# A feed-forward layer with routed experts on one core: the shared experts' chunks moved in beside the normalisation, one rounding moved to ScalarE, the router's steps spread over chunks 6 to 12

### What does this kernel compute?

```python
def _layernorm(x, eps=1e-05):
    ...
x = x + attention(_layernorm(x), Wq, Wk, Wv, Wo, Wb)   # delta rule, then softmax over keys
x = x + ffn(_layernorm(x), ...)

def ffn(x, gate_w, w_gate, w_up, w_down, sw_gate, sw_up, sw_down, shared_gate_w):
    probs = softmax(einsum('bsh,eh->bse', x, gate_w))          # 8 experts
    top_w, top_i = top_k(probs, 2)
    top_w = top_w / sum(top_w)
    combine = einsum('bsk,bske->bse', top_w, one_hot(top_i, 8))
    g, u = x @ w_gate[e], x @ w_up[e]                          # 256 -> 176, each expert
    moe_out = sum over e of ((silu(g) * u) @ w_down[e]) * combine[e]
    sh = silu(x @ sw_gate) * (x @ sw_up)                       # 256 -> 704
    shared_out = sh @ sw_down                                  # 704 -> 256
    return moe_out + shared_out * sigmoid(x @ shared_gate_w)
```

### What does the change do?

Only groups 0 and 1 are normalised, turned and scored ahead of the chunks; groups 2 to 7 follow inside chunks 0 to 5, with one pair of PSUM banks (4 and 5) for turns and logits. The order of the groups is 0 to 7. The rounded part of the product is written by ScalarE (`hidden_part`), the rest by VectorE (`hidden_rest`) after the router's step of that chunk. The router's steps stand in chunks 6 to 12, slots ahead of weights, and the later weights begin in chunk 13. The first two groups' gates are worked out on their own. GpSimd splits four groups ahead of the scatters, and later ones after the batches 0, 1 and 2. SyncE's loads are reordered to match. The diff, cut to its core:

```diff
-FIRST_LATE_CHUNK = 7
+FIRST_LATE_CHUNK = 13
...
-            for s in range(FIRST_GROUPS):
-                group(s)
+            for s in range(2, 4):
+                sp.wait_ge(m.e_y, 4 * s - 4)
+                residual(s)
+            for s in range(4, 6):
+                sp.wait_ge(m.e_parts, 2 * s - 2)
+                turned(s)
+            for i in range(2):
+                sp.wait_ge(m.e_sent[i], 16 * 16)
+                rows(i + 2)
+            for s in range(4, FIRST_GROUPS + 2):
+                if s >= 6:
+                    sp.wait_ge(m.e_parts, 2 * s - 2)
+                    turned(s)
+                sp.wait_ge(m.e_y, 4 * s - 4)
+                sp.wait_ge(m.e_sent[s // 2], 16 * 16)
+                residual(s)
             for i in range(NT // 8):
                 sp.wait_ge(m.e_sent[i], 16 * 16)
             sp.wait_ge(m.t_slots, 3)
...
         def _(pool):
             def split(s):
                 if s < 2:
-                    pool.wait_ge(m.f_te, 2 * (NTG - 2 + s) + 2)
+                    pool.wait_ge(m.f_te, 2 * s + 2)
                 else:
                     pool.wait_ge(m.e_xt[s % 2], 16 * (s // 2))
                     pool.wait_ge(m.e_g, NS * (s - 1))
...
-            for s in range(3):
+            for s in range(4):
                 split(s)
             pool.wait_ge(m.t_slots, 2)
             for i in range(NT // 8):
                 send(i)
-                if i < FIRST_GROUPS + 2 - 3:
-                    split(i + 3)
+                if i < FIRST_GROUPS + 2 - 4:
+                    split(i + 4)
             for i in range(RING):
                 pool.wait_ge(m.u_st[i], 16 * len(range(i, SLOT_TILES, RING)))
             for t in range(NT):
...
         def _(pe):
             def turn(j):
                 pe.wait_ge(m.f_xn, j + 1)
-                if j >= 2:
-                    pe.wait_ge(m.f_te, 2 * j - 2)
+                if j:
+                    pe.wait_ge(m.f_lge, j)
                 for k in range(2):
                     for q in range(4):
-                        last = nc.tensor.transpose(bank(4 + 2 * (j % 2) + k)[:, P * q:P * q + P],
+                        last = nc.tensor.transpose(bank(4 + k)[:, P * q:P * q + P],
                                                    m.xm[:, j % 2, q, P * k:P * k + P], m.ident[:])
                 last.then_inc(m.f_t, 1)
 
             def logits(j):
                 pe.wait_ge(m.f_te, 2 * j + 2)
-                if j > 0:
-                    pe.wait_ge(m.f_lge, j)
                 for q in range(4):
                     for k in range(2):
-                        last = nc.tensor.matmul(bank(3)[:, (E + 1) * q:(E + 1) * (q + 1)],
+                        last = nc.tensor.matmul(bank(4)[:, (E + 1) * q:(E + 1) * (q + 1)],
                                                 m.xs[:, j % 2, k, P * q:P * q + P], m.gt[:, k, :],
                                                 start=k == 0, stop=k == 1)
                 last.then_inc(m.f_lg, 1)
             def counts():
                 both = m.both16[:].rearrange("p t e -> p (t e)")
                 pe.wait_ge(m.t_both, 1)
+                pe.wait_ge(m.f_lge, NTG)
                 nc.tensor.matmul(bank(4)[:, 0:NT * E], m.tri16[:], both, start=True, stop=True)
                 nc.tensor.matmul(bank(5)[:, 0:NT * E], m.ones16[:], both, start=True, stop=True).then_inc(m.t_counts, 1)
 
...
             def down(chunk):
-                pe.wait_ge(m.e_low, 2 * chunk + 2)
+                pe.wait_ge(m.e_low, chunk + 1)
                 if chunk == 0:
                     pe.wait_ge(m.f_split, 8)
-                    pe.wait_ge(m.f_te, 2 * NTG)
...
             def shared(first, end):
                 up(first)
                 for chunk in range(first, end):
+                    if chunk + 2 < NTG:
+                        turn(chunk + 2)
                     if chunk + 1 < end:
                         up(chunk + 1)
+                    if chunk + 2 < NTG:
+                        logits(chunk + 2)
+                    if chunk == 7:
+                        counts()
                     down(chunk)
-                    if chunk == 2:
-                        counts()
 
             pe.wait_ge(m.f_const, 80)
-            turn(0)
-            for j in range(NTG):
-                if j + 1 < NTG:
-                    turn(j + 1)
+            for j in range(2):
+                turn(j)
                 logits(j)
             shared(0, FIRST_CHUNKS)
             for i in range(3):
...
 
             def copy_out(j):
                 act.wait_ge(m.f_t, j + 1)
+                if j in (2, 3):
+                    act.wait_ge(m.e_parts, 2 * j - 2)
+                if j >= 4:
+                    act.wait_ge(m.f_xs[j % 2], 16 * (j // 2 - 1))
                 if j >= 2:
-                    act.wait_ge(m.f_xs[j % 2], 16 * (j // 2))
                     act.wait_ge(m.f_lg, j - 1)
                 for k in range(2):
-                    nc.scalar.copy(m.xs[:, j % 2, k, :], bank(4 + 2 * (j % 2) + k)[:]).then_inc(m.f_te, 1)
+                    nc.scalar.copy(m.xs[:, j % 2, k, :], bank(4 + k)[:]).then_inc(m.f_te, 1)
 
             def silu(chunk):
                 act.wait_ge(m.e_g, chunk + 1)
...
+            def hidden_part(chunk):
+                act.wait_ge(m.e_h, chunk + 1)
+                if chunk >= 2:
+                    act.wait_ge(m.e_d, chunk - 1)
+                nc.scalar.copy(m.h[:, chunk % 2, 0], m.hw[:, chunk % 2]).then_inc(m.e_hi, 1)
+
...
+            for j in range(2):
                 copy_out(j)
-            act.wait_ge(m.t_dve, 2)
-            nc.scalar.activation(m.ex[:], m.ex[:], ACT.Exp).then_inc(m.t_exp, 1)
-            nc.scalar.activation(m.lg[:, :, E], m.lg[:, :, E], ACT.Exp, scale=-1.0).then_inc(m.t_exp, 1)
+            act.wait_ge(m.f_lge, 2)
+            nc.scalar.activation(m.lg[:, 0:8, E], m.lg[:, 0:8, E], ACT.Exp, scale=-1.0).then_inc(m.t_exp, 1)
+            silu(0)
             for chunk in range(FIRST_CHUNKS):
-                silu(chunk)
+                if chunk + 2 < NTG:
+                    copy_out(chunk + 2)
+                hidden_part(chunk)
+                if chunk == 6:
+                    act.wait_ge(m.t_dve, 4)
+                    nc.scalar.activation(m.ex[:], m.ex[:], ACT.Exp).then_inc(m.t_exp, 1)
+                    nc.scalar.activation(m.lg[:, 8:, E], m.lg[:, 8:, E], ACT.Exp, scale=-1.0).then_inc(m.t_exp, 1)
+                if chunk + 1 < FIRST_CHUNKS:
+                    silu(chunk + 1)
                 i = late_weights(chunk)
                 if i is not None:
                     if i == EARLY_WEIGHTS:
...
+            def gates(tiles):
+                step(nc.vector.tensor_scalar(gate[:, tiles], gate[:, tiles], 1.0, None, ALU.add))
+                step(nc.vector.reciprocal(m.gate[:, tiles], gate[:, tiles]))
+
...
             def hidden(chunk):
                 v = chunk % 2
                 dve.wait_ge(m.e_s, chunk + 1)
                 if chunk >= 2:
-                    dve.wait_ge(m.e_low, 2 * chunk - 2)
+                    dve.wait_ge(m.e_low, chunk - 1)
                 nc.vector.tensor_tensor(m.hw[:, v], m.sg[:, v, :], bank(2 * v + 1)[:], ALU.mult).then_inc(m.e_h, 1)
-                dve.wait_ge(m.e_h, chunk + 1)
-                if chunk >= 2:
-                    dve.wait_ge(m.e_d, chunk - 1)
-                nc.vector.tensor_copy(m.h[:, v, 0], m.hw[:, v]).then_inc(m.e_low, 1)
-                dve.wait_ge(m.e_low, 2 * chunk + 1)
+
+            def hidden_rest(chunk):
+                v = chunk % 2
+                dve.wait_ge(m.e_hi, chunk + 1)
                 nc.vector.tensor_tensor(m.h[:, v, 1], m.hw[:, v], m.h[:, v, 0].bitcast(F32), ALU.subtract) \
                     .then_inc(m.e_low, 1)
 
...
-            normalise(0)
-            for j in range(NTG):
-                if j + 1 < NTG:
-                    normalise(j + 1)
-                logits_out(j)
-            exponents()
+            for j in range(4):
+                normalise(j)
+                if j >= 2:
+                    logits_out(j - 2)
+            dve.wait_ge(m.t_exp, 1)
+            gates(slice(0, 8))
             for chunk in range(FIRST_CHUNKS):
                 hidden(chunk)
-                if chunk < 2:
-                    choose(chunk)
-                elif chunk == 2:
-                    weigh()
-                elif chunk == 3:
+                if chunk + 2 < NTG:
+                    logits_out(chunk + 2)
+                if chunk + 4 < NTG:
+                    normalise(chunk + 4)
+                if chunk == 6:
+                    exponents()
+                    choose(0)
+                elif chunk == 7:
+                    choose(1)
+                elif chunk == 8:
                     sum_tiles()
-                elif chunk == 4:
+                elif chunk == 9:
                     sum_experts()
                     places()
-                elif chunk == 5:
+                elif chunk == 10:
                     slots(0)
```

(70 more changed lines are left out.)

### Where does the old version spend its time?

One profiled execution on the slowest core, in us unless ns is written; L12 is line 12 of the kernel. 1 busy time (PEld: TensorE's weight loads), 2 busy tenths in 40 slices (PEclk: granted clock), 3 DMA queues, 4 the chain that ended last, 5 costly groups with the idle time before them and its releaser, 6 DMA issues. The chain is left out here.

```text
span 1871.4 us, 52644 instructions
## 1 busy us (share of the span) xinstructions
PE 1378.3 (74%) x21826; PEld 929.0 (50%) x21826; DVE 1127.0 (60%) x2177; ACT 687.6 (37%) x1241; POOL 584.7 (31%) x735
## 2 busy tenths in 40 slices
PE   2943355455554527998899989988977889799996
PEld 2831244444443411433444443343357777699975
DVE  5885858465772246666666666666432775455476
ACT  0333433333222120555455545544631131255510
POOL 0735234345453340222111303211101276000075
PEclk9975555555555555999999999999985999799998
DMA  5022000000000089455345626424025263233344
GB/s 114 0 90 92 2 5 4 27 4 27 4 4 27 4 177 315 86 110 86 66 105 85 119 53 125 75 35 96 1 94 203 106 223 126 82 122 120 111 148 131
DMA packets 110552, 159.30 MB, mean 85 GB/s; under 512 B 12924, under 2 KB 84924, under 8 KB 108668
## 3 DMA queue, kind: packets, MB, share of 16 engines
q1 hardware_dynamic: 96576, 133.80, 28.5%
q0 software_dynamic: 6144, 16.79, 2.8%
q10 hardware_dynamic: 7612, 5.48, 1.1%
HBM read 87.72 MB, written 67.90 MB: 83 GB/s over the span
## 5 line engine op out<-in xcount | busy, mean ns | idle before, releaser
L1345 DVE TENSOR_REDUCE nmax<-psum 128x1 f32<-128x512 f32 (+3 forms) x608 | 384.2, 660 | 185.8 <-PE psum L1157 118.3
L1293 ACT ACTIVATE p<-psum 128x1024 f32<-128x1024 f32 (+3 forms) x352 | 298.7, 876 | 288.6 <-PE psum L1181 163.5
L1153 PE MATMUL psum<-ks,qs 96*128 96x512 bf16 (+3 forms) x768 | 226.8, 348 | 46.6 <-DMA ks<-part_dram 16.5
L1153 PEld LDWEIGHTS psum<-ks,qs 96*128 96x128 bf16 x768 | 66.3, 99 | 223.4 <-DVE nmax L1345 139.8
L1207 PE MATMUL psum<-p,vg 128*32 128x512 f32 (+3 forms) x1536 | 161.5, 501 | 0.8 <-ACT p L1293 0.8
L1181 PE MATMUL psum<-qs,ks 99*128 99x512 bf16 (+3 forms) x512 | 150.0, 345 | 15.8 <-DMA qs<-mrows 7.9
L581 ACT COPY wu<-psum 32x512 f32<-32x512 f32 x128 | 73.7, 576 | 236.3 <-PE psum L474 234.0
L1602 PE MATMUL psum<-xt_parts,ws 128*128 128x512 f32 x576 | 144.9, 402 | 0.0
L947 POOL CAST parts<-raw 128x1024 bf16<-128x1024 f32 x36 | 37.4, 1038 | 281.9 <-issue 280.4
L1539 POOL DMA_INDIRECT rows<-y_slots,slot x64 | 63.0, 984 | 197.4 <-DMA y_slots<-rows 177.1
L416 POOL TENSOR_TENSOR vt<-vn,rowmask 128x256 f32<-128x256 f32 x64 | 57.8, 902 | 205.5 <-DVE vn L686 205.5
(11 more groups left out here) (212 smaller groups left out, 2699.7 us busy)
## 6 DMA issues: line engine op xcount, KB each, us to landing
part_dram<-parts SPq DMA_DIRECT2D x16, 768.0 KB, 4.4
qs<-part_dram SPq DMA_DIRECT2D x96, 128.0 KB, 4.3
ks<-part_dram SPq DMA_DIRECT2D x96, 128.0 KB, 6.6
x_slots<-ot SPq DMA_DIRECT2D x1, 9088.0 KB, 31.0
rows<-x_slots SPq DMA_DIRECT2D x71, 128.0 KB, 2.1
y_slots<-rows SPq DMA_DIRECT2D x71, 128.0 KB, 1.7
acc<-x_dram SPq DMA_DIRECT2D x16, 512.0 KB, 4.2
x<-in_L_attn_x_dram SPq DMA_DIRECT2D x16, 256.0 KB, 12.7
```

Of the source, the lines that this page charges most:

```text
L1153: last = nc.tensor.matmul(out[:, j], m.qs[0:QROWS, unit % 3, j0 + j, P * t:P * t + P], m.ks[0:QROWS, unit % 3, j0 + j, a:z], start=j == 0, ...
L1293: nc.scalar.activation(p, score_view(step), ACT.Exp).then_inc(m.v_exp, 1)
L1345: nc.vector.tensor_reduce(m.nmax[:, unit % 2, part, t, j0:j0 + n], at("max", unit, i)[:, 0:n * (z - a)].rearrange("p (i c) -> p i c", i=n) ...
```

### What were the times without the change?

| what | value |
|---|---|
| time, median of 3 runs | 1864.27 us (1862.84 to 1865.69) |
| time of the profiled execution | 1873.26 us |
| its span | 1871.4 us |
| TensorE matmul, busy | 1378.3 us, 74% of the span |
| VectorE, busy | 1127.0 us, 60% |
| ScalarE, busy | 687.6 us, 37% |
| GpSimd, busy | 584.7 us, 31% |
| mean granted clock of TensorE | 0.801 of full |

### What was predicted before the run?

The prediction took TensorE to set the end around the change: 1864.3 - 3.3 (earlier last `up`) + 12.5 (later experts), about 1873.5 us, less 0 to 1 us for ScalarE's rounding, so 1873 us; range 1860 to 1893 us, eight times in ten.

### Did it help?

Change in run time: +2.1%.

The changed kernel takes 1901.77 us (1900.25 to 1904.8), where the kernel before takes 1863.74 us beside it: a ratio of 1.0206, interval 1.0193 to 1.0218. That is 38 us slower.

The account below looks back on a forecast made before the run.

Parts of the forecast that it names:

- Slower: Whole kernel: forecast 1873 us from 1864.3 us; chance 0.76 of being slower by over 0.2%.
- The split that waits for chunk 29, with the fourth batch of scatters behind it: Between last `up` and experts: `split(6)`, 16 scatters, landing and load take 28.5 us instead of 16.0, 12.5 us lost.
- Chunks 0 to 5 at 9.7 us each, a wait of 2.4 us at each `down`: Chunks 0 to 5: normalise and logits_out delay each `down` some 2.4 us; a chunk with its group takes about 9.7 us.
- the missing waits: Chunks 0 to 5, faster side: normalisation hides behind full-clock matmuls, giving back 6 x 2.4 us, about 1859 us; no separate chance.
- The last `up` of the first 30 chunks ending 3 us earlier than before: End of chunk 29's `up`: near 1591 instead of 1594.45 us, 3 us gained, with some 4 us more exposed in chunk 6.
- The last stage (from the first gather to the end), counted as 0 to 1 us gained: Last stage: ScalarE's rounding takes 0.43 us per chunk from VectorE; TensorE and gathers limit, so 0 to 1 us gained.
- A clock that stays at half: Chunks 0 to 5, slow side: TensorE's clock stays at 0.50, costing some 30 us more; no separate chance given.

### Why was the prediction wrong?

The main cause of the 38 us is that work was put, on engines that run their lists in order, ahead of something that TensorE waited for. Two such places carry it, and they do not overlap. With GpSimd's list alone put back (the fourth batch of scatters ahead of `split(6)` again) the ratio to the kernel before fell from 1.0206 to 1.0091, and the stretch between the last `up` and the experts from 34.8 to 15.7 us. With the rest of each product alone put ahead of normalisation and router steps in the first 30 chunks it fell to 1.0058, and the last `up` came 27.6 us earlier. With both it was 0.995, faster than before. All times below count from the first turn of the second block. The forecast was 29 us too low: 15 us of that lie before the last `up`, 6 us between it and the experts, 8 us in the last stage.

- **Slower: right in direction, far too small.** I forecast 1873 us, 9 us slower, with a range up to 1893 us; it was 1901.77 us.
- **The split that waits for chunk 29, with the fourth batch of scatters behind it: right mechanism, size too small.** I took 28.5 us from the last `up` to the experts; it was 34.8 us. The sum (split, 16 scatters, landing, load) left out that the split's input would itself be late: its load stood in SyncE's list behind a residual that waits for the third batch (the split began at 1602.55 us of the span, the last `up` had ended at 1599.8, 2.7 us), and that turn and rounding lie between loaded rows and the first expert matmul (1631.79 to 1634.60 us, 2.8 us). I had counted 12.5 us lost; 18.8 us were, and 19.1 us came back.
- **Chunks 0 to 5 at 9.7 us each, a wait of 2.4 us at each `down`: nearly right, in part by luck.** 10.3 us were measured on average, but as 10.9 us where a `normalise` stands in the chunk (0 to 3, a wait of 2.19 us) and 7.9 us behind them (0.9 us); I had put one in all six. I read the wait, but treated it as a given price and not as the main danger: behind it the matmuls were slower too. The chunk costs 6.87 us without it. As the way to a faster kernel I had priced the missing waits at 6 x 2.4 = 14.4 us for the whole kernel. That was too small: the time to the `down` of chunk 5 alone fell by 19.8 us when the wait went.
- **The last `up` of the first 30 chunks ending 3 us earlier than before: the step that failed most.** I expected it at about 195 us; it came at 210.4 us, a loss of 12. I took chunks 6 to 29 as they had been, with 4 us more. But chunks 5 to 12 took 48.0 us, where the seven chunks that held the router before (0 to 7) took 37.5 us: a router step now delays the `down` of its own chunk, and TensorE waits 6.48 us in chunk 6 for what used to run beside the first `up`. With the rest of the product put ahead they still took 43.5 us, since the wait moved to the counting matmuls (7.54 us): these last 6 us go with where the router's steps stand, and no run tested that place by itself. And chunks 12 to 24, nearly all with late weights in them, took 66.9 us, where the twelve chunks that held these weights before took 60.5 us, because ScalarE rounds and fetches the weights of a chunk only behind the SiLU of the next. With that order alone put back they took 58.3 us.
- **The last stage (from the first gather to the end), counted as 0 to 1 us gained: wrong in sign.** It grew from 96.3 to 104.2 us. The final sums, which wait for gathers, stand ahead of the rest of the product, and TensorE waited 3.15 us for the first `down`. With the rest first the stage took 98.3 us; over seven traces the order is worth about 4 us, and 2 us stay unexplained. I had looked at how busy VectorE was and not at what the moved instruction would stand behind.
- **A clock that stays at half: half right.** I put it at 30 us on the slow side, as all or nothing. It went up and down instead: a mean of 0.70 over the first 54 us, 0.83 over the same stretch without the waits.

### What carries over to other kernels?

An engine's list is in order, so moving an instruction is judged by what it comes to stand behind: each instruction that TensorE waits for belongs ahead of everything that waits for a transfer or another group. When a buffer's refill needs the last use of the old content, it must not stand ahead of independent work that a later stage waits for. Overlap that was bought with a small wait in every turn of a loop may be worth nothing. Without the waits the last `up` came 15.7 us earlier than in the kernel before (182.8 against 198.5 us); with them 19.8 us were lost by chunk 5 alone, because the matmuls behind each wait of 2.19 us were slower as well (a `down` of 2.93 instead of 1.66 us).

### What did the runs show of the hardware?

A wait of about 2 us at every `down` went with a lower clock of TensorE in chunks 0 to 3 (granted 0.70 over 54 us), while without the waits the same stretch, with the same slow start, was granted 0.83 and the 46 us behind the start 1.00. The rows, from the kernel with the rest of the product put first in the first 30 chunks:

```profile
1397.00:1451.00 54.00, 50.34 (x307) 45.86 (x308) 19.01 (x48) 16.47 (x28) 6.93 (x4) 0.83 0.53 197
...
1416.00:1462.00 46.00, 45.06 (x308) 40.94 (x307) 18.06 (x42) 15.63 (x27) 2.50 (x2) 1.00 0.54 195
```

The length of a single wait does not settle it. The first line is from the kernel after, the second from the kernel before:

```profile
1507.97 1.68 PE L1619 MATMUL psum<-wsd,h 128*128 128x256 f32 x12 [2.01 <-DVE h L1936]
...
1548.06 2.93 PE L1620 MATMUL psum<-wsd,h 128*128 128x256 f32 x12 [1.88 <-DVE h L1914]
```

The Trainium skill, in "TensorE: Matmul & The Clock Gate", section "What's actually happening", says that "the default state is throttled, and activity releases the throttle"; this case's traces agree, with 0.50 in the stage that normalised before the change and 1.0 in the 46 us of chunks nearly without waits.

VectorE was slow where GpSimd's subtraction ran. From the timeline of the kernel after:

```profile
1540.35 2.40 POOL L1524 TENSOR_TENSOR xt_parts<-xs,xt_parts 128x1024 fp32r<-128x1024 f32 x1
1540.42 3.07 DVE L1837 TENSOR_TENSOR wr<-rows,wr 128x704 fp32r<-128x704 f32 x1 [1.34 <-ACT wr L1712]
```

The same VectorE instruction takes 0.89 us at 1536.22 us and in most other chunks of this trace; here it ended 0.74 us after GpSimd's, so it made little progress while that ran. The Trainium skill, in "Advanced Engine Details and Errata", section "GPSIMD Details", says that the two engines share a read and a write interface and conflict when VectorE has two SBUF inputs; the trace agrees, with 3.07 against 0.89 us.
